# Half of attention's row sums on DVE, dispatch in groups of eight, and PE one tile ahead in the sorted rows

### What is the reference?

```python
# attention, z = layernorm(h)
scores = jnp.einsum('bhnd,bhmd->bhnm', q, k) / sqrt(Dh)
attn = jax.nn.softmax(scores, axis=-1)
sa = jnp.einsum('bhnm,bhmd->bhnd', attn, v)
...
# top-1 experts, x = layernorm(h); E = 8, D = 128, H = 512
logits = xf @ Wg + bg
scores = jax.nn.softmax(logits, axis=-1)
top_s, top_i = jax.lax.top_k(scores, 1)
for e in range(n_experts):
    h = jax.nn.relu(xf @ W1[e] + b1[e]) @ W2[e] + b2[e]
    out = jnp.where((idx == e)[:, None], h, out)
out = out * sc[:, None]
```

### What does the change do?

In attention the first half of the heads is exponentiated without an accumulator, and DVE sums those rows itself. Dispatch works in eight groups of eight elements: a group is normalized (by ACT, straight into its rows), routed, ranked and scattered, with a running start for each expert in a region of its own, so that no count of the later groups is needed. A row of zeros no longer fills all of the slots: one tile of them is written behind each region's end, and the tiles are found by a table of rows. In the top-1 stage PE transposes a tile ahead and multiplies the hidden values of the tile before only behind the next tile's, with four working buffers of experts.

```diff
+REGION = N + TILE
+EMPTY_TILE = E * REGION
...
# attention
                 for j in range(HALF):
                     h = half * HALF + j
+                    if half == 0:
+                        last = act.activation(probs[f][:, j, :], scores_of(p, f)[:, j, :], ACT.Exp,
+                                              bias=neg_top[:, b, h:h + 1], scale=-1.0)
+                    else:
+                        last = act.activation(probs[f][:, j, :], scores_of(p, f)[:, j, :], ACT.Exp,
+                                              bias=neg_top[:, b, h:h + 1], scale=-1.0,
+                                              accum_out=row_sum[:, b, h:h + 1])
...
+            def sum_rows(g, b):
+                dve.wait_ge(exp_done, NHF * g + 2 * b + 1)
+                dve.tensor_reduce(row_sum[:, b, 0:HALF], probs[2 * b][:], AX_X, ALU.add).then_inc(row_summed, 1)
+
             def invert(g, b):
                 dve.wait_ge(exp_done, NHF * g + 2 * b + 2)
+                dve.wait_ge(row_summed, GB * g + b + 1)
...
                         if here(g2) and f in COPY_DVE:
                             copy_turned(dve, dve.tensor_copy, g2, f, kept_dve)
+                    if here(g):
+                        sum_rows(g, b)
                     if here(g + 2) and b == 0:
                         moments(g + 2)
...
# dispatch: WB = 2 * GB, NW = B // WB
# SP
-            sp.dma_start(T.slot_rows[0:NTILES * TILE, :].rearrange("(i n) c -> n i c", n=128),
-                         over(empty[:], NTILES * TILE // 128)).then_inc(emptied, 16)
...
+            sp.wait_ge(ends_done, 1)
+            for e in range(E):
+                row = sp.value_load(end_row[0:1, e:e + 1], min_val=e * REGION, max_val=e * REGION + N)
+                sp.dma_start(T.slot_rows[bass.ds(row, TILE), :].rearrange("(i n) c -> n i c", n=128),
+                             over(empty[:], TILE // 128)).then_inc(emptied, 16)
...
# GpSimd
+            rstd_of(0)
...
+            rstd_of(1)
+            for w in range(NW):
+                if w + 2 < NW:
+                    rstd_of(w + 2)
+                dispatch(w)
...
# PE
             transposes(0, 0)
...
             route(0, 0)
+            for w in range(NW):
+                if w + 1 < NW:
+                    transposes(w + 1, (w + 1) % 2)
+                places(w)
+                if w + 1 < NW:
+                    route(w + 1, (w + 1) % 2)
...
# ACT
+            normalize(0)
+            keep_zT(0, 0)
+            copy_h(0)
+            for w in range(NW):
+                if w + 1 < NW:
+                    normalize(w + 1)
+                exponentials(w)
+                if w + 1 < NW:
+                    keep_zT(w + 1, (w + 1) % 2)
+                    copy_h(w + 1)
...
# DVE
+            for w in range(NW):
+                choose(w, w % 2)
+                if w + 2 < NW:
+                    moments(w + 2)
+                score(w)
+                put(w, w % 2)
...
# top-1 tiles: PE
             def tile(w, a):
-                transposes(w, a)
-                if at_least(4 * w + a, 1):
-                    out_of_hidden(4 * w + a - 1, (a + 1) % 2)
+                i = 4 * w + a
                 into_hidden(w, a)
-
+                if below(i, NTILES - 1):
+                    transposes(w + (a + 1) // 4, (a + 1) % 4)
+                if at_least(i, 1):
+                    out_of_hidden(i - 1, (a - 1) % 4)
...
# SP
+                row = sp.value_load(T.tile_row[0:1, bass.ds(i, 1)], min_val=0, max_val=EMPTY_TILE)
+                sp.dma_start(rows[a][:], T.slot_rows[bass.ds(row, TILE), :].rearrange("(s n) c -> n s c", n=128)
                              ).then_inc(rows_in[a], 16)
```

More of the change, by code:

```diff
@@ L2339, in stage_dispatch @@
[L2339 to L2357, removed]
-        slot = sb("di_slot", [128, B], I32)
+        stats = sb("di_stats", [L, WB, 6])
+        mv = sb("di_mv", [L, WB, 2])
+        var_eps = sb("di_var_eps", [L, WB])
@@ new lines, in stage_dispatch @@
+        neg_mean = sb("di_neg_mean", [L, WB])
+        neg_half = sb("di_neg_half", [L, WB])
+        eps = sb("di_eps", [L, WB])
+        rstd = sb("di_rstd", [L, WB])
+        shift_by = sb("di_shift_by", [L, WB])
+        zT = [sb(f"di_zT{p}", [D, 2, GB * L]) for p in range(2)]
+        rows = sb("di_rows", [128, B, ROW])
+        best = sb("di_best", [L, WB])
+        less = sb("di_less", [L, WB, E])
+        preference = sb("di_preference", [L, WB, E])
+        preference_int = sb("di_preference_int", [L, WB, E], I32)
@@ new lines, in stage_dispatch @@
+        first = sb("di_first", [L, WB])
+        hot = sb("di_hot", [L, WB, E], BF16)
+        hot_sum = sb("di_hot_sum", [L, E], BF16)
+        score_sum = sb("di_score_sum", [L, WB])
+        region_int = sb("di_region_int", [L, E], I32)
+        start = [sb(f"di_start{p}", [L, E]) for p in range(3)]
+        place = sb("di_place", [L, WB, E])
+        slot_f = sb("di_slot_f", [L, WB])
+        slot = sb("di_slot", [128, B], I32)
+        end_row = sb("di_end_row", [1, E], I32)
+        tiles_int = sb("di_tiles_int", [1, E], I32)
@@ L2359, in stage_dispatch @@
+        tiles_shifted = sb("di_tiles_shifted", [1, E], I32)
+        tiles = sb("di_tiles", [1, E])
+        ones_e = sb("di_ones_e", [1, E])
+        tile_end = sb("di_tile_end", [1, E])
+        gap = sb("di_gap", [1, E])
         tile_no = sb("di_tile_no", [1, NTILES])
@@ L2361, in stage_dispatch @@
         passed = sb("di_passed", [1, NTILES, E])
+        gaps = sb("di_gaps", [1, NTILES, E])
         tile_expert_f = sb("di_tile_expert_f", [1, NTILES])
[L2363 to L2366, removed]
+        gap_sum = sb("di_gap_sum", [1, NTILES])
+        tile_row_f = sb("di_tile_row_f", [1, NTILES])
+        p_zT = [ps(f"di_p_zT{p}", [D, 2, 512]) for p in range(2)]
+        p_logits = [ps(f"di_p_logits{p}", [L, 2, WB, E]) for p in range(2)]
+        p_place = ps("di_p_place", [L, WB, E])
+        p_count = ps("di_p_count", [L, E])
         weights_in = sem("di_weights_in")
@@ L2458, in _ @@
             pe.wait_ge(weights_in, 32)
[L2460 to L2472, removed]
-                last.then_inc(logits_made, 1)
@@ L2475, in _, with transposes @@
-            pe.wait_ge(step, 1)
-            pe.matmul(p_logits[:], ones_row[:], over(b_gate[:], B), start=True, stop=False, skip_group_check=True)
+            pe.wait_ge(ones_set, 1)
+            pe.wait_ge(consts, 4)
+            def transposes(w, p):
+                pe.wait_ge(z_done, w + 1)
+                if w >= 2:
+                    pe.wait_ge(zT_kept, 2 * (w - 1))
+                for b in range(WB):
+                    last = pe.transpose(p_zT[p][:, b // GB, b % GB * L:(b % GB + 1) * L], rows[0:L, w * WB + b, 0:D],
+                                        T.ident[0:L, 0:L])
+                    if b % GB == GB - 1:
+                        last.then_inc(zT_made, 1)
@@ new lines, in route @@
+            def route(w, p):
+                if w >= 2:
+                    pe.wait_ge(first_done, w - 1)
+                    pe.wait_ge(hot_done, w - 1)
+                pe.matmul(p_logits[p][:, 0], ones_row[:], over(b_gate[:], WB), start=True, stop=False,
+                          skip_group_check=True)
+                for b in range(WB):
+                    if b % GB == 0:
+                        pe.wait_ge(zT_kept, 2 * w + b // GB + 1)
+                    last = pe.matmul(p_logits[p][:, 0, b, :], zT[p][:, b // GB, b % GB * L:(b % GB + 1) * L], w_gate[:],
+                                     start=False, stop=True, skip_group_check=True)
+                last.then_inc(logits_made, 1)
@@ new lines, in places @@
+            def places(w):
+                pe.wait_ge(hot_done, w + 1)
+                if w >= 1:
+                    pe.wait_ge(placed, w)
+                pe.matmul(p_place[:], earlier[:], hot[:], start=True, stop=False, skip_group_check=True)
+                for b in range(WB - 1):
+                    last = pe.matmul(p_place[:, b + 1:WB, :], all_ones[:], over(hot[:, b, :], WB - 1 - b),
+                                     start=False, stop=(b == WB - 2), skip_group_check=True)
+                last.then_inc(counts_made, 1)
+                pe.wait_ge(hot_summed, w + 1)
+                if w >= 1:
+                    pe.wait_ge(started, w + 1)
+                pe.matmul(p_count[:], all_ones[:], hot_sum[:], start=(w == 0), stop=True,
+                          skip_group_check=True).then_inc(counts_made, 1)
@@ L2478, in _ @@
             transposes(0, 0)
-            transposes(1, 1)
             route(0, 0)
[L2481 to L2488, removed]
-            pe.matmul(p_total[:], all_ones[:], hot_bf[:], start=True, stop=True).then_inc(counts_made, 1)
-            pe.matmul(p_before[:], earlier[:], hot_bf[:], start=True, stop=True).then_inc(counts_made, 1)
+            for w in range(NW):
[4 more added lines that the diff above has]
+                    route(w + 1, (w + 1) % 2)
@@ L2492, in _ @@
         @block.scalar
         def _(act):
```

(165 more changed lines are left out.)

151 lines of the change are left out of this document (56 added, 95 removed).

### Where does the old version spend its time?

The page is one execution under the profiler, slowest core; times in us unless marked ns, Lnnn a source line. Parts: engine busy times, 40 slices in busy tenths (PEclk is TensorE's granted clock), DMA queues, the critical chain, the costliest instruction groups (busy, mean ns, idle before and its releaser), DMA issues. The chain is left out here.

```text
span 1654.2 us, 29655 instructions
## 1 busy us (share of the span) xinstructions
PE 1070.1 (65%) x8133; PEld 705.3 (43%) x8133; DVE 856.1 (52%) x2249; ACT 580.3 (35%) x1838; POOL 1000.1 (60%) x928
## 2 busy tenths in 40 slices
PE   5448888886711117675517999999995750078885
PEld 4315555554211115453402554555453550067775
DVE  4736666666867972111135766776672670023332
ACT  2239898984100113121102333333321330034442
POOL 4947777774300557777749988988880327624443
PEclk9769999998755558787857999999998655589998
DMA  3120000001600104333360444444344562223321
GB/s 69 37 93 13 0 0 0 0 1 31 174 8 0 7 3 98 69 50 68 31 116 11 85 84 71 74 79 85 61 83 81 165 214 106 96 75 85 82 83 31
DMA packets 167674, 104.12 MB, mean 63 GB/s; under 512 B 99449, under 2 KB 160133, under 8 KB 166468
## 3 DMA queue, kind: packets, MB, share of 16 engines
q1 hardware_dynamic: 148885, 81.87, 22.2%
q0 software_dynamic: 16896, 21.23, 6.3%
q10 hardware_dynamic: 1839, 0.36, 0.1%
HBM read 53.95 MB, written 50.41 MB: 63 GB/s over the span
## 5 line engine op out<-in xcount | busy, mean ns | idle before, releaser
L1847 POOL TENSOR_TENSOR oa_prod_pool<-oa_q,oa_k 128x1680 f32<-128x1680 f32 (+7 forms) x128 | 297.5, 2365 | 54.1 <-ACT oa_q L2083 41.6
L701 ACT ACTIVATE at_probs<-at_p_s,at_neg_top 125x125 f32<-125x125 f32 x512 | 178.8, 382 | 37.5 <-DVE at_neg_top L769 37.4
L505 POOL TENSOR_TENSOR at_probs<-at_probs,at_inv_sum 125x500 f32<-125x500 f32 x128 | 127.8, 1019 | 57.5 <-DVE at_inv_sum L774 57.5
L2679 POOL DMA_INDIRECT out_dram<-tp_result,tp_token x80 | 79.8, 998 | 123.3 <-DVE tp_result L2772 111.1
L2190 DVE TENSOR_TENSOR oa_prod_dve<-oa_p_q,oa_k 128x1728 f32<-128x1728 f32 (+1 forms) x64 | 127.8, 2003 | 8.6 <-ACT oa_k L2090 8.6
L1457 POOL DMA_INDIRECT h_rows<-ec_y,ec_rows_out x64 | 100.6, 1572 | 24.3 <-issue 22.9
L1950 PE MATMUL oa_p_zk<-oa_dense,oa_v_ones 125*32 125x125 f32 x1024 | 91.7, 528 | 35.4 <-DMA oa_dense<-diagonals 35.4
L701 ACT ACTIVATION_READ_ACCUMULATOR at_probs<-at_p_s,at_neg_top 125x1 f32 x512 | 114.5, 224 | 0.0
L1146 POOL TENSOR_TENSOR ch_numbers<-ch_hot_lo,ch_seq_no 125x2048 bf16<-125x2048 bf16 x8 | 42.5, 5314 | 106.5 <-DVE ch_hot_lo L1341 106.5
L2740 ACT ACTIVATE tp_hidden<-tp_p_hidden,tp_now 128x256 f32<-128x256 f32 x160 | 70.8, 474 | 98.4 <-PE tp_p_hidden L2704 98.4
L584 PE MATMUL at_p_s<-at_k_heads,at_q 64*125 64x500 f32 x256 | 72.7, 641 | 37.0 <-ACT at_probs L701 35.4
(11 more groups left out here) (343 smaller groups left out, 2614.6 us busy)
## 6 DMA issues: line engine op xcount, KB each, us to landing
slot_rows<-di_empty SPq DMA_DIRECT2D x1, 10320.0 KB, 45.1
tp_rows<-slot_rows SPq DMA_DIRECT2D x40, 258.0 KB, 2.7
diagonals<-oa_probs SPq DMA_DIRECT2D x16, 515.6 KB
oa_dense<-diagonals SPq DMA_DIRECT2D x16, 500.0 KB
oa_dense<-diagonals SPq DMA_DIRECT2D x16, 372.0 KB
experts<-in_m_pack_dram SPq DMA_DIRECT2D x1, 4112.0 KB, 51.2
ec_w<-in_e_w_dram SPq DMA_DIRECT2D x16, 256.0 KB, 3.3
diagonals<-at_zeros SPq DMA_DIRECT2D x2, 1953.1 KB
```

The costliest lines, as they stand in the source:

```text
L505: pool.tensor_tensor(probs[f][:], probs[f][:], over(inv_sum[:, b, half * HALF:(half + 1) * HALF], L, 2), ALU.mult).then_inc(divided, 1)
L701: last = act.activation(probs[f][:, j, :], scores_of(p, f)[:, j, :], ACT.Exp, bias=neg_top[:, b, h:h + 1], scale=-1.0, accum_out=row_sum[: ...
L1847: last = pool.tensor_tensor(prod_pool[SLOT[u]][:, a:e, :, lo:L], query_window(q_sb[p], e - a, lo), key_window(p, e - a, first, lo), ALU.mult)
L2679: pool.indirect_dma_start(out=T.out_rows, out_offset=bass.IndirectOffsetOnAxis(ap=token[a][:, s:s + 1], axis=0), in_=result[a][:, s, :], i ...
```

### How fast was the old version?

| | |
|---|---|
| median of three runs | 1656.04 us |
| profiled execution | 1656.05 us, span 1654.2 us |
| 100 to 395 us (in attention) | PE 243.12, DVE 184.79, ACT 251.02, POOL 210.82 us busy of 295 |
| 1297 to 1452 us (dispatch) | PE 44.04, DVE 50.06, ACT 26.33, POOL 83.12 us busy of 155; granted clock 0.50 |
| 1452 to 1654 us (top-1 tiles) | PE 162.34, DVE 71.66, ACT 82.93, POOL 79.82 us busy of 202; granted clock 0.96 |

### What was predicted before the run?

The prediction took three stages, each ending before the next begins, so that gains add: attention 10, dispatch 32 and sorted rows 18 us off 1656 give 1596 us, range 1576 to 1620.

### What happened to the run time?

The kernel now needs 3.5% less time.

The kernel takes 1598.02 us (median of four runs, 1596.98 to 1599.33) against 1655.82 us on the same chip: a ratio of 0.9648, 95% interval 0.9631 to 0.9665, 57.8 us less. The forecast was 1596 us in 1576 to 1620. The total fits better than its parts, so the parts come first.

What follows compares the result with a forecast made beforehand.

Steps and rivals of the forecast that it cites:

- Dispatch: Dispatch stage: with groups of eight the first scatter starts 43 us earlier, GpSimd's rstd blocks cost 11 us, net 32 us.
- Attention: Attention stage: four fewer accumulator reads per batch element save 23 us of ACT, of which 10 us were counted as gain.
- The fear of DVE's sums: Attention: DVE's sums delay inversion and minima by 0.65 us in all 64 elements, +42 us, about 1665 us; slower: chance 0.03.
- Sorted rows: Last stage: PE's 0.6 us wait per tile for ACT's hidden values goes; less late reloaded rows, 18 us of 24.

### Why the total was right and two of its three terms were not

The change took the kernel from 1655.82 to 1598.02 us, 57.8 us less. The main cause, half of the gain, is that the scatters of dispatch now run while later groups are still being worked out. With dispatch in groups alone the kernel took 29.0 us less than before; with the whole change but every scatter held until the last group had its slots, 39.0 of the 57.8 us came back. That is more than the grouping gives, because work in groups is slower to its last slot: held, the first scatter starts 75.1 us after the stage's first work, against 66.9 before. The whole change without its attention part gave 41.1 us, so PE's new order in the sorted rows brought 41.1 - 29.0 = 12.1 us, and attention 57.8 - 41.1 = 16.7 us. At the borders of the stages the traces show 30.3, 11.6 and 17.1 us.

**Dispatch: right, in size too.** The forecast said that the first scatter would start about 24 us after the stage's first work instead of 67, and that blocks of GpSimd's work between scatters (the reciprocal standard deviations of later groups) would give 11 us back, 32 us net. The trace shows 21.3 us instead of 66.9, and 93.5 us from the first to the last scatter instead of 79.8, so 45.6 - 13.7 = 31.9 us at the last scatter. The next stage's first tile comes 14.2 us behind it instead of 12.6, which leaves 30.3. The zero fill that was dropped is not the cause: before, it was issued at 1300.3 us and landed 45.1 us later, 17 us ahead of the first scatter at 1362.16, and the kernel with held scatters has no fill either and is 39.0 us slower than the changed one.

**Attention: the mechanism right, the term too small.** The forecast gave 10 us, counting the accumulator reads saved in half of the elements because PE starts the other scores behind its own work. In the steady state that holds: a pair of turns (eight of the 64 batch elements) goes from 34.95 to 33.48 us while ACT's work falls by 2.87 us, and eight pairs make 8 x 1.47 = 11.8 us. What the step left out is TensorE's clock. Before, in three of the six middle pairs, the granted clock fell from 1.00 to about 0.5 (from 2.4 to 1.2 GHz) for under 4 us, and these pairs took 36.6 us: 3 x 1.6 = 4.9 us more. After, all six hold 1.00. Some 2 us more lie in attention's opening pair, ahead of these six, where the granted clock from 115 to 120 us was 0.58 before and 0.89 after. Together that is 18.7 us, where attention's last transposes come 18.2 us earlier in the trace (397.8 to 379.6). With the old attention put back into the changed kernel, the granted clock from 111 to 391 us was again 0.97 and the exponentials took as long as before (278.8 and 278.7 us).

The clock's share differs from one profiled execution to the next. The three traces with the old attention show the fall in two or three of the six middle pairs; of the four with the new one, two show it in none and two in the first of the six (35.1 and 35.2 us, against 33.5 for the others). From 115 to 120 us it was 0.60, 0.62 and 0.75 in the three other kernels with the new attention, so the 0.89 of this trace is not all due to the change. PE's wait for ACT at the head of a pair was 2.06 us before and 1.25 us after. That the shorter wait keeps the clock up is not shown: the same 2.06 us also stood ahead of pairs that kept 1.00, and with the sums on DVE left out a wait of 1.70 us stood ahead of pairs that all kept it.

**The fear of DVE's sums was unfounded.** The forecast's strongest way to a slower kernel said that sums of 0.65 us on DVE would delay inversions and minima in all 64 elements, 42 us, and give about 1665 us. That figure does not follow from its terms: 1656 + 42 is 1698, and with nearly all other gains eaten little comes off it. The sums take 0.66 us each, and leaving them out changed the time by 1.0 us, inside the interval. They run while ACT works on the second half, with the inversion behind them due only after that half.

**Sorted rows: the step that failed.** The forecast said that PE's wait for ACT's hidden values, 0.6 us a tile, would go, 24 us over 40 tiles, and that lateness of reloaded rows would take 6 of them. The wait went (0.4 us left in the whole stage). But both sizes were wrong. From one tile's transposes to the next tile's it took 4.59 us before and 4.27 after; with eight buffers for the loaded rows in place of four, the changed kernel took 20.7 us less and 3.73 us a tile. So the new order can give (4.59 - 3.73) x 39 = 33.5 us, and late rows took 21 us of it: with four buffers the change gets 12 us. The order of before, which was not run with eight buffers, had no such wait to lose: its trace lists no wait of PE for reloaded rows behind the first tile's. The 24 us were short, by the trace, because the second product's row shows too little of the gap ahead of it. The weight loads that go with that product stood idle longer, from 1500 to 1600 us 18.0 us in place of 13.4, or 0.82 us for each of 22 tiles, and 0.82 x 39 = 32 us:

```profile
L2713 PEld LDWEIGHTS tp_p_y<-tp_now,tp_hidden 128*128 128x128 f32 x352 | 40.9, 192 | 18.0 <-issue 18.0
```

The 6 us were short because the order cuts a load's lead. The transposes did not move: in both kernels PE makes them between one tile's hidden values and the next's, although the change was described as transposing a tile ahead. What moved is the second product, which comes a tile later, and with it the weighting of the tile's output, which releases the row buffer. On top of that the row's address is looked up. The timeline before, from the end of the weighting to the next load and to the transposes that use the buffer again:

```profile
1500.46 0.60 DVE L2772 SCALAR_TENSOR_TENSOR tp_result<-tp_plus_b,tp_rows 128x128 f32<-128x128 f32 x2
...
1501.24 0.37 SPq L2663 DMA_DIRECT2D tp_rows<-slot_rows  x1
...
1509.44 0.38 PE L2694 MATMUL tp_p_xT<-ident,tp_rows 128*128 128x128 f32 x2
```

and after:

```profile
1482.26 0.61 DVE L2873 SCALAR_TENSOR_TENSOR tp_result<-tp_plus_b,tp_rows 128x128 f32<-128x128 f32 x2
...
1483.68 0.37 SPq L2748 DMA_DIRECT2D tp_rows<-slot_rows  x1
...
1486.93 0.38 PE L2779 MATMUL tp_p_xT<-ident,tp_rows 128*128 128x128 f32 x2
```

From release to use 8.4 us passed before (1501.06 to 1509.44) and 4.1 us after (1482.87 to 1486.93). From release to issue 0.18 us became 0.81 us, and a load lands 2.8 us after its issue, so 3.6 of the 4.1 us are needed; in the next tile, where PE came back sooner, it waited 0.98 us. In the old order the look-up was hidden (179.3 us from the first to the last transposes with it, 179.0 without); in the new order it lies on a loop that closes late. How much of the 21 us is the look-up's and how much the later release's is open: no run parts them. The Trainium skill, "DMA: Bandwidth & Descriptors", section "Latency and other measured facts", puts the floor of a tensor_load at about 600 ns; if the look-up is that instruction, which no row here shows, the 0.63 us agree. The Trainium skill, "Perfetto Trace Analysis", section "Optimization Strategy" under "Identifying Performance Opportunities", says that a gap that repeats on the engine that should be saturated can mean that there is not enough SBUF or PSUM for the next tile, and names the buffer count. The trace agrees: the gap stood in about every second tile, and four more buffers took it out, 20.7 us.

That the total came out within 2 us of the forecast is luck: the two misses, 7 us too little in attention and 6 us too much in the sorted rows, cancelled. Measured are 16.7 + 29.0 + 12.1 = 57.8 us, forecast were 60 us.

### What carries over to other kernels?

When a step is moved back by a tile, count anew the lead of every buffer that is released behind it: here a load had to fit between the later release of its buffer and a use that had not moved, and four more buffers were worth more (20.7 us) than the new order alone had brought (12.1 us). Where a long serial issue (64 scatters at 1.27 us) waits for the last of a stage's work, grouping is worth about what the first issue gains (66.9 - 21.3 = 45.6 us here) less what the issuing engine must then do between groups (13.7 us). Before a wait is priced at its own length, look at the granted clock in each repetition of the loop: equal loops of 34.95 and 36.6 us differed by the clock alone.

### What did the runs show of the hardware that was not expected?

- TensorE's granted clock fell in the midst of a busy loop: before, in every second of the middle pairs of attention (0.95 over the pair, 0.52 from 252.22 to 254.03 us), although the pairs do the same work behind the same wait of 2.06 us. In the profiled execution of the changed kernel it fell in none.
- A look-up of a load's address from SBUF adds 0.63 us between the release of a buffer and the issue of its load on SyncE (0.18 to 0.81 us; 0.17 to 0.19 in all 36 reloads before, 0.81 to 0.87 after).
- A block for the reciprocal standard deviations of eight batch elements holds GpSimd for 2.3 us (1296.36 to 1298.67 us), most of it the power of -0.5, 1.67 us for 125 x 8 against 1.02 us for 125 x 4 before.
